# Splitting a read into quarters, a fourth gather in flight, two stops of GpSimd, and a new order in a DLRM kernel

## Chip, cores and metric

The kernel runs on one core of one Trainium2 chip. The metric is the device time in microseconds; the time before is the median of 3 runs.

## What is computed

For each of 2048 samples, 26 embedding rows of 64 floats are gathered (one per table). A dense vector of 256 floats is given too. `LN` is a layer norm with scale and shift.

```
e = stack(tbl_f[ids[:, f]])                  # 2048 x 26 x 64
x = LN(dense @ Wd.T)                         # 2048 x 128
y = LN(e @ Ws.T)                             # 2048 x 26 x 128
y = LN over 32 of (y mixed over n by Wsi)    # 2048 x 32 x 128
T = [x; y]                                   # 33 x 128 per sample
Z = T T^T, its 528 entries below the diagonal
z = LN(Zflat @ Wl.T), first 384 of 512
h = relu([z, dense] @ W1 + b1); h = relu(h @ W2 + b2); out = h @ W3
```

## The kernel before

All 26 tables are one table in HBM. The samples come in NB = 16 batches of SB = 128, a batch in UB = 4 units of 32 samples; units are counted through, k = 0 to 63 (four in a batch, so unit 8 is the first of batch 2, counted from 0). A unit needs 26 x 32 = 832 rows, in gathers of 128 rows of 256 bytes: 8 gathers for the first unit of a batch, 6 for each of the others (PAIRS = 4, 3, 3, 3), 416 in all. Every engine has its order of instructions written out by hand, with semaphores, in a loop over batches (`body(i, n)`, with the steps j = 0 to 3 inside). The loop has two rounds more than batches, since the stages of one unit are spread over several steps.

**GpSimd** issues the gathers (L441), in the order of the units. `rows` has room for four units; before the first gather of unit k it waits for rows_ready of unit k - 4. UNDER_WAY = 3 is the number of gathers on the way: a gather waits until the third before it in the same unit has landed.

**TensorE** (PE) has in a step: transposes of the rows just gathered (`p_t`, L505), the mixing by Wsi of the unit before (`p_u`, L527 and L530), the squared norms (`p_q`, L541, from `et`, which is ACT's copy of `p_t`), the projection of the unit before (`p_y`, L575 to L585), and the products T T^T of the unit before that (`p_z`, L602, 64 matmuls). Step 3 adds the transposes of the packed products (`zc`, L565 and L570) and the 15 layer matmuls with Wl (L469 to L474), step 0 the norm's transposes and half of the first hidden layer (L452), step 1 the other half, step 2 the second hidden layer (L639), step 3 the output (L553).

**ACT** copies `et` (L740), `ut_high` (L748), squares y (L783), copies `zs` (L788), takes roots (L791 is `y_sd`), and has the relus (L707, L710). In step 3 it packs `zb` into `zc` (L733, L735) ahead of `et`. **DVE** (VectorE) has `ut_low` (L987), the row norms (L992 to L1002, the last of which sets rows_ready), sums and scales of y (L1020 to L1033), the parts of the layer norm (L966 to L973), and `zt_high`/`zt_low` of the packed products.

**SP** issues the DMAs. After each unit it stores `zs`, a quarter of the batch's products, to a scratch tensor in HBM (L381). In step 1, after both halves are stored, it reads the whole batch back with the samples turned onto the partitions (L390): four DMAs of 32 partitions each, in pieces of 34 floats (136 bytes), 4096 pieces in all.

The last batches have no units behind them. There (n = NB and NB + 1) the order is written out by hand: layer, norm and hidden layers of batch 14 in round NB, of batch 15 in round NB + 1.

Of the kernel before, what the change touches and what calls it, by code (L numbers as in the profile page):

```python
# [19 lines left out]
D = 64  # L20
E = 128
# [22 lines left out]
UNDER_WAY = 3  # L44
# [60 lines left out]
def dlrm_kernel(nc, a):  # L105

    scratch = nc.dram_tensor("products", (NB, 128, GB, SLOTS), F32, kind="Internal").ap()
    with ExitStack() as ctx:
# [177 lines left out]
        zb_in = sem("zb_in")  # L286
# [17 lines left out]
        h1_half_done = sem("h1_half_done")  # L304
# [44 lines left out]
        def _(sp):  # L349
# [75 lines left out]
        def _(pool):  # L425

            for n in range(NB):
                for j in range(UB):
# [7 lines left out]
                    for g in range(2 * PAIRS[j]):  # L436
                        if g >= UNDER_WAY:

# [8 lines left out]
        def _(pe):  # L447

            def hidden_1(n, m, chunks, out, start=True, stop=True):
# [6 lines left out]

            def turn_z_hat(i):
# [5 lines left out]
            def layer_matmuls(i, n):  # L463
# [4 lines left out]
                for c in range(KC):  # L468
                    nc.tensor.matmul(p_b[:], zt_high[:, c, :], wk_low[:, c, :], start=c == 0, stop=False)  # L469
                for c in range(KC):  # L470
                    nc.tensor.matmul(p_b[:], zt_high[:, c, :], wk_high[:, c, :], start=False, stop=False)  # L471
                pe.wait_ge(zt_low_ready, 2 * i)
                for c in range(KC):
                    last = nc.tensor.matmul(p_b[:], zt_low[:, c, :], wk_high[:, c, :], start=False, stop=c == KC - 1)  # L474
                last.then_inc(l_done, 1)
# [18 lines left out]
            def body(i, n):  # L494
                units, layer, top = stages(n)
                for j in range(UB):
# [52 lines left out]
                    if j == 3 and top and n < NB:  # L549
# [5 lines left out]
                        last.then_inc(out_done, 1)  # L555
                    if j == 3 and layer:
# [14 lines left out]
                    if lag1:  # L571

                        after(pe, y_ready, k - 1)
                        for h in range(2):
                            nc.tensor.matmul(p_y[:, 512 * h:512 * h + 512], bias_w[D * h:D * h + D, :],  # L575
                                             bias_c[D * h:D * h + D].rearrange("r s c -> r (s c)"),
                                             start=True, stop=False)
                        pe.wait_ge(ut_high_ready, k)
                        for w in (wy_low, wy_high):
                            for h in range(2):  # L580
                                nc.tensor.matmul(p_y[:, 512 * h:512 * h + 512], w[D * h:D * h + D, :],
                                                 ut_high[D * h:D * h + D, :], start=False, stop=False)
                        pe.wait_ge(ut_low_ready, k)
                        for h in range(2):
                            last = nc.tensor.matmul(p_y[:, 512 * h:512 * h + 512], wy_high[D * h:D * h + D, :],  # L585
                                                    ut_low[D * h:D * h + D, :], start=False, stop=True)
                        last.then_inc(y_done, 1)
                    if j == 0 and units:
# [54 lines left out]
                    if j == 0 and n == NB:  # L643

                        layer_matmuls(NB - 1, NB - 1)
                    if j == 1 and n == NB:

                        turn_z_hat(NB)
                        pe.wait_ge(dt_ready, 2 * NB)
# [4 lines left out]
                    if j == 2 and n == NB:  # L654

                        pe.wait_ge(h1_ready, 4 * (NB - 1))
                        for m in range(2):
                            for c in range(4):
                                last = nc.tensor.matmul(p_y[:, 512 + 128 * m:640 + 128 * m],
                                                        w2[:, c, 128 * m:128 * m + 128], h1[:, c, :],  # L660
                                                        start=c == 0, stop=c == 3)
                        last.then_inc(h2_done, 1)
                    if j == 3 and n == NB:

                        pe.wait_ge(h2_ready, 2 * (NB - 1))
                        for c in range(2):
                            last = nc.tensor.matmul(p_u[0:1, 256:384], w3[:, c:c + 1], h2[:, c, :], start=c == 0, stop=c == 1)
                        last.then_inc(out_done, 1)
# [3 lines left out]
                    if j == 0 and n == NB + 1:  # L672

                        for m in range(4):
                            hidden_1(NB + 1, m, (3, 4), p_y[:, 512 * (m // 2) + 128 * (m % 2):512 * (m // 2) + 128 * (m % 2) + 128],
                                     start=m % 2 == 0, stop=False)
                        turn_z_hat(NB + 1)
                        pe.wait_ge(hz_ready, NB)
                        for m in range(4):
                            last = hidden_1(NB + 1, m, (0, 1, 2),  # L680
                                            p_y[:, 512 * (m // 2) + 128 * (m % 2):512 * (m // 2) + 128 * (m % 2) + 128],
                                            start=False, stop=m % 2 == 1)
                            if m % 2 == 1:
                                last.then_inc(h1_half_done, 1)
                    if j == 2 and n == NB + 1:

                        pe.wait_ge(h1_ready, 4 * NB)
                        for m in range(2):
                            for c in range(4):
                                last = nc.tensor.matmul(p_q[:, 128 * m:128 * m + 128],  # L690
                                                        w2[:, c, 128 * m:128 * m + 128], h1[:, c, :],
                                                        start=c == 0, stop=c == 3)
                        last.then_inc(h2_done, 1)
# [10 lines left out]
        def _(act):  # L704
# [14 lines left out]
            def body(i, n):  # L719
                units, layer, top = stages(n)  # L720
                for j in range(UB):
                    k = UB * i + j
                    now, lag1, lag2 = present(n, j)
                    if j == 3 and top and n < NB:
# [3 lines left out]
                        relu_2(1, p_b)  # L728
                    if j == 3 and layer:
                        act.wait_ge(zb_in, 64 * i)  # L730
# [6 lines left out]
                    if now:  # L737
                        act.wait_ge(et_put, k + 1)
                        after(act, q_done, k)
                        nc.scalar.copy(et[:, 0:PAIRS[j], :].rearrange("d m r -> d (m r)"), p_t[:, 0:128 * PAIRS[j]]  # L740
                                       ).then_inc(et_ready, 1)
                    if j == 0 and top and n < NB:
                        act.wait_ge(l_var_ready, i - 1)
                        nc.scalar.activation(l_sd[:], l_mv[:, 1:2], ACT.Sqrt, bias=eps_col[:]).then_inc(l_sd_ready, 1)
                    if lag1:
                        act.wait_ge(u_done, k)
                        after(act, y_done, k - 1)
                        nc.scalar.copy(ut_high[:], p_u[:]).then_inc(ut_high_ready, 1)  # L748
# [31 lines left out]
                    if lag1:  # L780
                        act.wait_ge(y_done, k)
                        after(act, y_summed, k - 1)
                        nc.scalar.activation(y_sq[:].rearrange("e b p -> e (b p)"), p_y[:], ACT.Square).then_inc(sq_ready, 1)  # L783
                    if lag2:
# [3 lines left out]
                        nc.scalar.copy(zs[:, j % 2].rearrange("r g c -> r (g c)"), p_z[:, 0:GU * SLOTS]).then_inc(zs_ready, 1)  # L788
                    if lag1:
# [21 lines left out]
                    if j == 2 and n == NB:  # L811

                        act.wait_ge(h1_done, NB - 1)
                        after(act, h2_done, NB - 2)
                        for m in range(4):
                            relu_1(m, p_y[:, 128 * m:128 * m + 128])
# [316 lines left out]
```

## Time and profile before

| | |
|---|---|
| Median of 3 runs | 603.82 us (601.9 to 608.78) |
| Profiled execution, its own time | 602.04 us |
| Its span, first to last instruction | 600.2 us |
| Mean granted TensorE clock | 0.972 |
| Busy: PE, DVE, ACT, GpSimd | 529.2, 443.2, 275.7, 400.3 us |
| Gathers | 416 |

The span is from the first to the last instruction of the profiled execution; its own time holds 1.8 us besides. Busy time doesn't count the issue time that stands before a DMA instruction.

### The profile page before, as it was taken

The numbers are of one execution on the slowest core, as the hardware profiler recorded it, in microseconds if no ns is written. First come the engines' busy times: TensorE is split into PE (matmuls) and PEld (weight loads), VectorE is DVE, ScalarE is ACT, GpSimd is POOL, SyncE is SP. The second block draws the span as 40 slices with busy tenths as digits, with TensorE's granted clock in tenths as the row PEclk, the third lists the DMA queues.
The fourth block names the chain that finished last, engine by engine and source line by source line (L and its number), as shares of the span: only waits on it lengthen the run. The fifth ranks groups of instructions, "written<-read, shape, count | busy, mean of one in ns | idle before, by whom it ended". The sixth has DMA issues, their size and how long they took to land.

```text
span 600.2 us, 18465 instructions
## 1 busy us (share of the span) xinstructions
PE 529.2 (88%) x7293; PEld 444.0 (74%) x7293; DVE 443.2 (74%) x862; ACT 275.7 (46%) x647; POOL 400.3 (67%) x420
## 2 busy tenths in 40 slices
PE   2588779899898989899998999898989989998776
PEld 1465558788687878787886878787877868787565
DVE  5387888678787878687886878787887868787601
ACT  0125444545454454546454454636445544645221
POOL 6677777776776777676777777677777777773000
PEclk9889889999999999899998999999999999999889
DMA  3534251515133151515152251515151341515020
GB/s 89 150 115 117 46 85 41 91 46 90 35 69 64 45 89 36 89 45 88 34 83 50 47 88 34 89 44 91 44 90 35 65 69 45 88 38 71 29 39 2
DMA packets 96281, 39.03 MB, mean 65 GB/s; under 512 B 76289, under 2 KB 88193, under 8 KB 96257
## 3 DMA queue, kind: packets, MB, share of 16 engines
q1 hardware_dynamic: 82946, 25.06, 22.5%
q0 software_dynamic: 13312, 13.66, 11.8%
q8 instruction: 15, 0.25, 0.2%
q14 instruction: 8, 0.07, 0.0%
HBM read 29.76 MB, written 8.92 MB: 64 GB/s over the span
## 4 chain that ended last, share of the span: by engine, by line
POOL 29%; PE 21%; DMA 16%; issue 16%; DVE 10%; ACT 5%; SPq 2%; POOLq 0%; ACTq 0%; DVEq 0%
POOL rows L441 29%; DMA rows<-in_table,index 8%; DMA zb<-products 5%; PE p_u L530 2%; PE p_q L541 2%; PE p_b L469 2%; DMA products<-zs 2%; PE p_z L602 2%; PE p_b L471 2%; SPq L390 2%; PE p_b L474 2%; PE p_y L452 2%; ACT y_sq L783 1%; DVE var_e L995 1%; DVE prod L992 1%
## 5 line engine op out<-in xcount | busy, mean ns | idle before, releaser
L441 POOL DMA_INDIRECT rows<-in_table,index x416 | 400.0, 962 | 145.8 <-issue 117.7
L530 PEld LDWEIGHTS p_u<-wsi_c,rows_n 128*128 128x128 f32 x512 | 83.9, 196 | 2.9
L1033 DVE TENSOR_TENSOR feat<-p_y,y_rs 128x1024 f32<-128x1024 f32 x64 | 78.4, 1225 | 9.1 <-DVE y_rs L1030 3.7
L1020 DVE TENSOR_REDUCE y_sum<-y_sq 128x32 f32<-128x1024 f32 x64 | 78.0, 1218 | 8.9 <-ACT y_sq L783 4.6
L530 PE MATMUL p_u<-wsi_c,rows_n 128*128 128x192 f32 (+4 forms) x512 | 83.2, 307 | 0.0
L541 PE MATMUL p_q<-gram,et 128*128 128x128 f32 x416 | 63.6, 294 | 20.6 <-ACT et L740 20.6
L987 DVE TENSOR_TENSOR ut_low<-p_u,ut_high 128x512 fp32r<-128x512 f32 x64 | 44.1, 689 | 42.3 <-ACT ut_high L748 42.3
L541 PEld LDWEIGHTS p_q<-gram,et 128*128 128x128 f32 x416 | 55.1, 202 | 24.0 <-ACT et L740 23.8
L783 ACT ACTIVATE y_sq<-p_y 128x1024 f32<-128x1024 f32 x64 | 64.7, 1011 | 8.0 <-PE p_y L585 7.9
L602 PEld LDWEIGHTS p_z<-feat 128*32 128x32 f32 x4096 | 46.9, 110 | 18.9 <-issue 14.5
L602 PE MATMUL p_z<-feat 128*32 128x34 f32 x4096 | 56.5, 200 | 0.2
L748 ACT CAST ut_high<-p_u 128x512 fp32r<-128x512 f32 x64 | 37.5, 586 | 40.0 <-PE p_u L530 39.7
L740 ACT COPY et<-p_t 128x512 f32<-128x512 f32 (+1 forms) x64 | 32.2, 504 | 51.2 <-PE p_t L505 51.1
L775 ACT ACTIVATE sd_e<-var_g 128x8 f32<-128x8 f32 (+1 forms) x64 | 13.3, 208 | 89.6 <-DVE var_g L997 84.3
L505 PE MATMUL p_t<-eye,rows 128*128 128x128 f32 x208 | 35.1, 284 | 17.9 <-DMA rows<-in_table,index 17.8
L791 ACT ACTIVATE y_sd<-y_sum,eps_col 128x32 f32<-128x32 f32 x64 | 20.6, 322 | 63.1 <-DVE y_sum L1020 63.1
L452 PE MATMUL p_b<-hz,w 128*128 128x128 f32 x336 | 49.5, 283 | 0.0
L452 PEld LDWEIGHTS p_b<-hz,w 128*128 128x128 f32 x336 | 41.9, 191 | 1.2
L505 PEld LDWEIGHTS p_t<-eye,rows 128*128 128x128 f32 x208 | 25.6, 146 | 22.6 <-issue 20.5
L992 DVE TENSOR_TENSOR prod<-p_q,rows 128x512 f32<-128x512 f32 (+1 forms) x64 | 37.2, 582 | 5.7 <-PE p_q L541 5.6
L1002 DVE TENSOR_TENSOR rows_n<-rows,rs_e 128x512 f32<-128x512 f32 (+1 forms) x64 | 37.8, 591 | 2.2
L995 DVE TENSOR_REDUCE var_e<-prod 128x8 f32<-128x512 f32 (+1 forms) x64 | 37.5, 587 | 2.2
(140 smaller groups left out, 859.3 us busy)
## 6 DMA issues: line engine op xcount, KB each, us to landing
products<-zs SPq DMA_DIRECT2D x64, 136.0 KB
zb<-products SPq DMA_DIRECT2D x64, 136.0 KB
rows<-in_table,index POOLq DMA_INDIRECT x416
dense_x<-in_dense SPq DMA_DIRECT2D x16, 128.0 KB
wl<-in_Wl_rows SPq DMA_DIRECT2D x1, 1280.0 KB, 6.9
w<-in_W SPq DMA_DIRECT2D x2, 512.0 KB
masks<-in_masks SPq DMA_DIRECT2D x1, 960.0 KB, 7.0
w1z<-in_W SPq DMA_DIRECT2D x1, 768.0 KB, 4.5
```

What stands on the lines that cost most here:

```text
L441: pool.indirect_dma_start(out=rows[:, j, g, :], out_offset=None, in_=a["table"], in_offset=bass.IndirectOffsetOnAxis(ap=index[:, n, t, g % ...
L452: last = nc.tensor.matmul(out, w1[:, c, 128 * m:128 * m + 128], hz[:, c, :] if c < 3 else dt_all[:, n - 2, c - 3, :], start=start and c == ...
L505: last = nc.tensor.transpose(p_t[:, 128 * m:128 * m + 128], rows[:, j, 2 * m:2 * m + 2, :].rearrange("r g d -> r (g d)"), eye[:])
L530: last = nc.tensor.matmul(p_u[:, NP * (lo - UH * of):NP * (hi + 1 - UH * of)], rows_n[:, t, :, :].rearrange("r h d -> r (h d)"), wsi_c[:, ...
L541: last = nc.tensor.matmul(p_q[:, 128 * m:128 * m + 128], et[:, m, :], gram[:], start=True, stop=True)
L602: last = nc.tensor.matmul(p_z[32 * s:32 * s + 32, SLOTS * g:SLOTS * g + SLOTS], f[:, 2:SLOTS], f, start=True, stop=True)
L783: nc.scalar.activation(y_sq[:].rearrange("e b p -> e (b p)"), p_y[:], ACT.Square).then_inc(sq_ready, 1)
L987: nc.vector.tensor_tensor(ut_low[:], p_u[:], ut_high[:].bitcast(F32), ALU.subtract).then_inc(ut_low_ready, 1)
L992: nc.vector.tensor_tensor(prod[:, 0:m].rearrange("r g d -> r (g d)"), p_q[:, 0:D * m], rows[:, j, 0:m, :].rearrange("r g d -> r (g d)"), A ...
L995: nc.vector.tensor_reduce(var_e[:, 0:m], prod[:, 0:m], AX, ALU.add).then_inc(var_summed, 1)
L1020: nc.vector.tensor_reduce(y_sum[:], y_sq[:], AX, ALU.add).then_inc(y_summed, 1)
L1033: nc.vector.tensor_tensor(feat[:, (j - 1) % UB, :, 2:SLOTS], p_y[:].rearrange("e (b p) -> e b p", p=NP), y_rs[:].unsqueeze(2).to_broadcast ...
```

## The change

- UNDER_WAY is 4.
- GpSimd waits, before the third gather of unit k, until p_q of unit k - 2 is done (q_done at k - 1), and before the fifth, until p_z of unit k - 4 is done (z_done at k - 3).
- The read of the products is by quarters: four DMAs of 8 partitions after each store, 16 in a batch. Quarters 0 and 1 are read in step 3 of their own batch (after zc_ready of the batch before), 2 and 3 in steps 0 and 1 of the next. For the last batch, two of the DMAs of quarter 3 are issued by ACT.
- ACT copies et first in every step; in step 3, packing comes after relu_2, et and ut_high.
- PE's p_y comes before the transposes of zc in step 3.
- In the last two rounds: the last unit's y is computed in the banks p_t and p_q, its ut_high and ut_low are moved forward; the layer matmuls of batch 14 are split (ten before, five after the z of the last unit but one); the relus of batch 14 are on DVE, those of batch 15 half on ACT, half on DVE; batch 15's first hidden layer has four banks, of which the part with the dense input is computed early; half of batch 14's second hidden layer stands ahead of batch 15's layer matmuls.
- The loops of ACT and DVE have the last batch written out, as PE's has.

The diff, cut to its core:

```diff
-UNDER_WAY = 3
+UNDER_WAY = 4
...
+            def read_quarter(of, quarter, rows=range(SQ)):
+                sp.sem_inc(read_begun, 1)
+                for s in rows:
+                    at = 32 * s + GU * quarter
+                    sp.dma_start(plain[at:at + GU],
+                                 scratch[of, 32 * s:32 * s + 32, GU * quarter:GU * quarter + GU, :].rearrange("p g c -> g p c")
+                                 ).then_inc(zb_in[quarter], 16)
...
-                    if j == 1 and layer:
-                        for m in range(2):
-                            sp.wait_ge(z_stored[m], 32 * i)
-                        sp.sem_inc(read_begun, 1)
-                        for s in range(SQ):
-                            sp.dma_start(plain[32 * s:32 * s + 32],
-                                         scratch[i - 1, 32 * s:32 * s + 32, :, :].rearrange("p g c -> g p c")
-                                         ).then_inc(zb_in, 16)
+                        if j < 2 and n < NB:
+                            sp.wait_ge(z_stored[j % 2], 32 * i)
+                            read_quarter(of, quarter)
+                        if (n, j) == (NB, 1):
+                            sp.wait_ge(z_stored[0], 32 * NB)
+                            read_quarter(NB - 1, 2)
+                            sp.wait_ge(z_stored[1], 32 * NB)
+                            read_quarter(NB - 1, 3, range(2))
+                        if j == 3:
+                            if layer:
+                                sp.wait_ge(zc_ready, 2 * i)
+                                sp.sem_inc(read_begun, 1)
+                            for m in range(2):
+                                sp.wait_ge(z_stored[m], 32 * i + 16)
+                                read_quarter(of, m)
...
                     for g in range(2 * PAIRS[j]):
+                        if g == 2:
+                            after(pool, q_done, k - 1)
+                        if g == 4:
+                            after(pool, z_done, k - 3)
                         if g >= UNDER_WAY:
```

On ACT (l_sd and ut_high move up in the same way, ahead of the packing):

```diff
+                    if now:
+                        act.wait_ge(et_put, k + 1)
+                        after(act, q_done, k)
+                        nc.scalar.copy(et[:, 0:PAIRS[j], :].rearrange("d m r -> d (m r)"), p_t[:, 0:128 * PAIRS[j]]
+                                       ).then_inc(et_ready, 1)
                     if j == 3 and top and n < NB:
                         act.wait_ge(h2_done, i - 1)
                         after(act, out_done, i - 2)
                         relu_2(0, p_b)
                         relu_2(1, p_b)
...
                     if j == 3 and layer:
-                        act.wait_ge(zb_in, 64 * i)
+                        for quarter in range(UB):
+                            act.wait_ge(zb_in[quarter], 64 * i)
...
-                    if now:
-                        act.wait_ge(et_put, k + 1)
...
```

On PE, in the last rounds:

```diff
+                    if j == 0 and n == NB:
+                        layer_matmuls(NB - 1, NB - 1, (0, 1))
                     if lag2:
-                        pe.wait_ge(y_ready, k - 1)
+                        pe.wait_ge(y_ready, UB * NB + 1 if (n, j) == (NB, 1) else k - 1)
...
                     if j == 0 and n == NB:
-                        layer_matmuls(NB - 1, NB - 1)
+                        layer_matmuls(NB - 1, NB - 1, (2,))
                     if j == 1 and n == NB:
+                        pe.wait_ge(dt_ready, 2 * NB)
+                        for m in range(2):
+                            hidden_1(NB + 1, m, (3, 4), h1_banks[m], stop=False)
                         turn_z_hat(NB)
+                        pe.wait_ge(zs_ready, UB * NB)
+                        for m in range(2, 4):
+                            hidden_1(NB + 1, m, (3, 4), h1_banks[m], stop=False)
```

## Rows read from the trace of the kernel before

**Rows 1.** The page's costly groups: the gathers, and PE's matmuls into p_q

```profile
L441 POOL DMA_INDIRECT rows<-in_table,index x416 | 400.0, 962 | 145.8 <-issue 117.7
L541 PE MATMUL p_q<-gram,et 128*128 128x128 f32 x416 | 63.6, 294 | 20.6 <-ACT et L740 20.6
```

**Rows 2.** The waits of GpSimd: us in total, times, longest

```profile
POOL rows L441 <- issue: 117.7, 386, 0.3
POOL rows L441 <- DMA rows<-in_table,index: 24.5, 27, 1.8
```

**Rows 3.** Timeline of GpSimd: start, duration, what, idle before it

```profile
78.34 0.95 POOL L441 DMA_INDIRECT rows<-in_table,index  x1 [0.30 <-issue]
...
316.43 0.94 POOL L441 DMA_INDIRECT rows<-in_table,index  x1 [1.76 <-DMA rows<-in_table,index]
...
503.10 0.94 POOL L441 DMA_INDIRECT rows<-in_table,index  x1 [0.30 <-issue]
```

**Rows 4.** Timeline of PE in the steps of units 1, 6, 16, 17 and 56

```profile
26.94 0.87 PE L505 MATMUL p_t<-eye,rows 128*128 128x128 f32 x3 [5.41 <-DMA rows<-in_table,index]
...
77.72 1.00 PE L602 MATMUL p_z<-feat 128*32 128x34 f32 x64
...
159.69 0.60 PE L505 MATMUL p_t<-eye,rows 128*128 128x128 f32 x4
...
168.02 0.49 PE L505 MATMUL p_t<-eye,rows 128*128 128x128 f32 x3
...
498.77 1.02 PE L602 MATMUL p_z<-feat 128*32 128x34 f32 x64
```

**Rows 5.** Windows: busy of each engine, granted clock (PEclk), DMA share

```profile
126.80:159.70 32.90, 31.23 (x455) 26.46 (x454) 26.41 (x52) 16.90 (x40) 23.70 (x26) 1.00 0.37 63
...
225.50:260.20 34.70, 32.51 (x455) 27.51 (x454) 26.42 (x51) 16.96 (x40) 25.36 (x27) 0.95 0.37 62
...
249.00:252.00 3.00, 0.95 (x4) 0.95 (x5) 1.13 (x2) 2.31 (x4) 2.02 (x3) 0.82 0.17 36
252.00:255.50 3.50, 3.50 (x21) 2.30 (x19) 2.56 (x8) 1.05 (x3) 2.71 (x3) 0.67 0.15 28
```

**Rows 6.** Timeline of all engines in step 3 of a batch

```profile
249.17 1.24 ACT L733 COPY zc<-zb 128x576 f32<-128x576 f32 x1 [0.75 <-DMA zb<-products]
...
250.52 0.48 ACT L740 COPY et<-p_t 128x384 f32<-128x384 f32 x1
...
251.05 1.65 PE L541 MATMUL p_q<-gram,et 128*128 128x128 f32 x6 [2.19 <-ACT et L740]
```

**Rows 7.** Chain of work before that: store and read of the products

```profile
239.86 2.22 DMA products<-zs
...
244.27 4.88 DMA zb<-products
```

**Rows 8.** Timeline of SP's queue: the four issues of that read

```profile
242.29 2.59 SPq L390 DMA_DIRECT2D zb<-products  x4
```

**Rows 9.** The chain that ended last, from the last gather on

```profile
545.38 4.47 DMA rows<-in_table,index
...
567.17 0.71 PE p_z L602 x57
...
570.70 6.34 PE p_y L452 x40
...
580.97 1.12 ACT zc L733
...
587.71 0.71 DVE l_stat L966
...
591.10 2.96 PE p_y L452 x24
594.06 0.02 issue
594.08 0.64 ACT h L707 x2
```

**Rows 10.** Timeline of PE after the last gather: the last unit's y

```profile
560.00 0.50 PE L575 MATMUL p_y<-bias_c,bias_w 64*128 64x512 f32 x2 [2.70 <-DVE feat L1033]
```

More of the change, by code:

```diff
@@ L285, in dlrm_kernel @@
         xt_ready = sem("xt_ready")
-        zb_in = sem("zb_in")
+        zb_in = [sem(f"zb_in{quarter}") for quarter in range(UB)]
         read_begun = sem("read_begun")
@@ L447, in _, with y_bank @@
         def _(pe):
+            def y_bank(n, h):
+                return p_y[:, 512 * h:512 * h + 512] if n < NB else (p_t, p_q)[h][:]
             def hidden_1(n, m, chunks, out, start=True, stop=True):
@@ L455, in hidden_1, with hidden_2 @@
                 return last
+            h1_banks = (p_t[:, 0:128], p_q[:, 0:128], p_z[:, 0:128], p_u[:, 0:128])
+            def hidden_2(m, out):
+                for c in range(4):
+                    last = nc.tensor.matmul(out, w2[:, c, 128 * m:128 * m + 128], h1[:, c, :], start=c == 0, stop=c == 3)
+                return last
             def turn_z_hat(i):
@@ L467, in layer_matmuls @@
                     pe.wait_ge(top_ready, 1)
[L468 to L475, printed above, removed]
+                if 0 in parts:
+                    for c in range(KC):
+                        nc.tensor.matmul(p_b[:], zt_high[:, c, :], wk_low[:, c, :], start=c == 0, stop=False)
+                if 1 in parts:
+                    for c in range(KC):
+                        nc.tensor.matmul(p_b[:], zt_high[:, c, :], wk_high[:, c, :], start=False, stop=False)
+                if 2 in parts:
+                    pe.wait_ge(zt_low_ready, 2 * i)
+                    for c in range(KC):
+                        last = nc.tensor.matmul(p_b[:], zt_low[:, c, :], wk_high[:, c, :], start=False, stop=c == KC - 1)
+                    last.then_inc(l_done, 1)
             pe.wait_ge(first_in, 16 * N_FIRST)
@@ L653, in body @@
                         last.then_inc(h1_done, 1)
-                    if j == 2 and n == NB:
+                    if j == 3 and n == NB:
                         pe.wait_ge(h1_ready, 4 * (NB - 1))
[L657 to L668, printed above, removed]
+                        hidden_2(0, p_y[:, 512:640])
                     if j == 3 and layer and n != NB - 1:
@@ L728, in body @@
                         relu_2(1, p_b)
+                    if j == 0 and top and n < NB:
+                        act.wait_ge(l_var_ready, i - 1)
+                        nc.scalar.activation(l_sd[:], l_mv[:, 1:2], ACT.Sqrt, bias=eps_col[:]).then_inc(l_sd_ready, 1)
+                    if lag1 and n < NB:
+                        act.wait_ge(u_done, k)
+                        after(act, y_done, k - 1)
+                        nc.scalar.copy(ut_high[:], p_u[:]).then_inc(ut_high_ready, 1)
                     if j == 3 and layer:
-                        act.wait_ge(zb_in, 64 * i)
+                        for quarter in range(UB):
+                            act.wait_ge(zb_in[quarter], 64 * i)
                         act.wait_ge(sum_put, i)
@@ L782, in body @@
                         after(act, y_summed, k - 1)
-                        nc.scalar.activation(y_sq[:].rearrange("e b p -> e (b p)"), p_y[:], ACT.Square).then_inc(sq_ready, 1)
+                        if n < NB:
+                            nc.scalar.activation(y_sq[:].rearrange("e b p -> e (b p)"), p_y[:], ACT.Square).then_inc(sq_ready, 1)
+                        else:
+                            for h, of in enumerate((p_t, p_q)):
+                                nc.scalar.activation(y_sq[:, UH * h:UH * h + UH].rearrange("e b p -> e (b p)"), of[:], ACT.Square
+                                                     ).then_inc(sq_ready, 1)
                     if lag2:
@@ L788, in body @@
                         nc.scalar.copy(zs[:, j % 2].rearrange("r g c -> r (g c)"), p_z[:, 0:GU * SLOTS]).then_inc(zs_ready, 1)
+                    if j == 3 and n == NB - 1:
+                        act.wait_ge(u_done, UB * NB)
+                        act.wait_ge(y_done, UB * NB - 1)
+                        nc.scalar.copy(ut_high[:], p_u[:]).then_inc(ut_high_ready, 1)
                     if lag1:
```

155 lines of the change are left out of this document (86 added, 69 removed).

## The prediction

> **What bounds the kernel now.** I read the page's table of costly groups first. GpSimd's 416 gathers lead it: 400.0 us of work and 145.8 us of gaps [rows 1], which with the first start at 3.4 us fill the time up to the last gather. The reader is to see there that the gap in front of almost every gather is "issue": GpSimd is not waiting, it simply takes so long between two gathers. The waits of GpSimd split it [rows 2]: 386 gaps of 117.7/386 = 0.305 us, and 27 waits of 24.5 us in all for an older gather's landing. Only a landing wait beyond the usual 0.305 us can be won: 24.5 - 27 x 0.305 = 16.3 us. The rest, 416 x (0.962 + 0.305) = 527 us, stays whatever the data do.
>
> Next, the place of these waits. One of 1.76 us stands before the gather at 316.43 [rows 3], 27 in 16 batches is less than two a batch, and the longest is 1.8 us [rows 2]. They fall into the time in which the previous batch's products are read back: after the read's last issue at 244.27 it takes 4.88 us to land [rows 7].
>
> Third, TensorE, by batch windows [rows 5]. A batch of four units takes 32.9 us at full clock, of which PE is busy 31.2, and 34.7 us where the granted clock averages 0.95. GpSimd needs 26 x 1.267 = 32.9 us without stalls, 33.9 with them. The two are near each other, so a gain on GpSimd is worth something only if TensorE gets faster too. It waits 20.6 us for et, about 1.4 a batch [rows 1], and the timeline shows why: ACT waits for the read, copies zc at 249.17, copies et only at 250.52, and PE's p_q waits 2.19 us until 251.05 [rows 6]. What is left is 32.9 - 1.4 = 31.5 us a batch.
>
> Last, the end: the last gather lands at 549.85, and 50 us follow of which nothing is GpSimd's [rows 9].
>
> **Four gathers under way.** A gather now waits for the one four before it, so each landing may be one period (1.25 us) later before it stalls. The longest wait is 1.8 us, 0.3 of it usual; 1.5 - 1.25 leaves 0.2 us in the worst places, nothing in the others. Gain 16.3 at most; I take 16.
>
> **Reads by quarters.** Sixteen DMAs of 8 rows in place of four of 32 rows; the bytes and the 136-byte pieces are the same. On SP's queue four issues took 2.59 us [rows 8], and ahead of them is a store of 2.22 us [rows 7]. At 0.65 us for one issue, 16 are 10 us of a 33 us batch. SP now also waits for its own store three times a batch (2.2 us each) and for zc_ready; behind it are queued only the next store and dense_x's load. The tightest stretch is the beginning of a batch: store 2.2 + eight issues of 0.65 = 7.4 us, inside PE's first step of 168.02 - 159.69 = 8.3 us [rows 4]. Cost nothing; should it not fit, the next store slips by the excess and zc with it. The last quarter has a fourth of the pieces, so I put its landing at 2 us after the last issue (the bound above is the 4.88 us of a whole read, below it the 2.22 us of a store [rows 7]); zc can be had some 2 us earlier.
>
> By the Trainium skill (DMA: Bandwidth & Descriptors, section on why a DMA increments its semaphore by 16) a DMA's slowest dimension decides over how many of the 16 DMA engines it is spread, so that reads of 8 rows would use eight engines, where 32 rows use all. No row of before shows a read of 8 rows. By it the pieces crowd on half of the engines, which is a rival below.
>
> **et ahead of the packing.** ACT's copy of et (0.48 us) goes ahead of relu_2, the wait for the read, and zc (1.55 us); ut_high goes ahead of zc as well. PE loses its 1.4 us wait a batch. zc_ready moves back by the two copies, about 1 us, and by as much as the read comes earlier it moves forward. y's matmuls (1.5 us), now ahead of the transposes of zc, cover that. What they no longer cover is the time from the transposes to the layer matmuls: there only z's 64 matmuls (0.8 us) lie beside ACT's zt_high (0.6 us) and DVE's two small ones; between 0 and 0.7 us of PE a batch, I take 0.3. PE: 31.8 us a batch, below GpSimd's 32.9, so this term is worth nothing by itself; it is what lets the 16 us through.
>
> There is a second effect. Over 249 to 252 us PE is idle most of the time, and after it the granted clock is 0.67 on the average, a stretch at 1.2 instead of 2.4 GHz [rows 5]. The Trainium skill has this as a rule (TensorE: Matmul & The Clock Gate, Part 1: an idle engine falls to half rate, and activity releases it), and the trace agrees. Without the et wait most of these drops should go, and the 34.7 us batches with them.
>
> **Two stops of GpSimd.** Before a unit's third gather it now waits until the q of two units before is done, before its fifth until z of four units before is done. Behind it are queued the remaining gathers, and everything. Waits in themselves cost nothing: gathers with and without one have the same 0.30 us gap [rows 3]. Late in the run the stops are met early: the fifth gather of unit 58 starts at 503.10 and the z it would wait for ended at 498.77 + 1.02 = 499.79, 3.3 us before [rows 3, 4]; that is the smallest margin I find in the last 20 units. PE's first step of 8.3 us [rows 4] stands against six gathers of 7.6 us, so PE can fall 0.7 us behind a landing there, and 2.6 us are left. Early it is otherwise: PE begins unit 1 at 26.94, when its gathers have landed [rows 4], and lags from there, as DVE prepares weights between the units. The z for unit 8's fifth gather ends at 77.72 + 1.00 = 78.72 and the gather starts at 78.34 [rows 3, 4]. Both now move by about the one long stall before unit 1 is complete (1.8 us at most), so the stop holds GpSimd by about 0.5 us here. In the batches after it PE gains on GpSimd by 1.1 us each, more where a drop of the clock goes. Cost 0.5 (bounds 0, the stop met early, and 3, if PE's lag in batches 2 and 3 grows by one more et wait and a drop).
>
> So the last gather ends 16 - 0.5 = 15.5 us earlier, and lands in about 4.2 instead of 4.47 us, as no whole read is in flight [rows 9]. Sum: 15.8.
>
> **The last two batches.** Times are kept on before's scale. The last unit's y waited 2.70 us for feat at 560.00 [rows 10]; in banks of its own it starts when ut_high is there, about 2 us earlier. Its z ended at 567.17 + 0.71 = 567.88, after the layer matmuls of batch 14 [rows 9]; it now ends at about 565.7, since y_sd on ACT stands behind the copy of the z before it. Then zs 0.4, store 2; on SP quarter 2's four reads and two of quarter 3 (3.4 us, partly beside the store), the other two on ACT; landing 2: zb at 572. zc, which began at 580.97 behind the relus of batch 14 [rows 9], can begin then, as DVE has these. h1 of batch 14 (570.70, 6.34 us [rows 9]) starts 2 us earlier and takes 4.9 us if the clock stays up: PE is free for zc's transposes at 573.5, when zc is done (573.7). The transposes (1.0), one half of h2 (1.05) and the layer matmuls (3.75) end at 579.7, where before DVE's l_stat started at 587.71 [rows 9]: 8.0 us earlier. Behind it the same chain (l_stat to h1 at 591.10, h1 2.96 us), with relus on two engines, where two in a row took 0.64 us, once for h1 and once for h2 [rows 9]: another 0.5. Gain 8.5; bounds 4 (the clock at half over h1 and the layer, 1.7 each, and reads that land 1 us later) and 10.
>
> **The sum.** 602.04 - 15.8 - 8.5 = 577.7 against the profiled execution's own time (span 600.2). The median of the runs, 603.82, stands 1.8 us higher, so I forecast 578.
>
> **Rivals.** (a) PE takes GpSimd's place. If the interval before the layer matmuls costs its 0.7 us and a drop of the clock is left in each third batch (1.8 us by 34.7 against 32.9), PE needs 31.5 + 0.7 + 0.6 = 32.8, on a par with GpSimd, and the stops then pass each delay on to the gathers; half of the 16 us are lost: 586. For it: the rates are that near. Against: the drops follow et waits. 0.12. (b) The quarter reads still delay the gathers, the two back to back as much as the whole read did and for longer than the fourth slot gives. If GpSimd stalls half as much as before, 8 us are lost: 586. For: the read's 4.88 us [rows 7]. Against: eight issues spread over 5 us feed the same pieces more slowly. 0.10. The Trainium skill's rule on the spread over engines (the page and section above), under which 8 rows keep to half of them, would bring this about. (c) The end gives only 2 to 3 us, because it is bound by the chain store, read, copy: 584. 0.08. (d) Slower. The stops lock GpSimd to PE in every batch: PE's step with the layer matmuls is the longest, its z is last, and a late z holds the gathers that feed the next step, which makes the next z late. It decides once PE falls 2.6 us behind the landings in every batch; to lose all of 24.3 us and 6 more it must hold GpSimd by 1.9 us in each of 16. Against: the margin of 3.3 us. 0.03. (e) The stops have no effect and the change is only a tidier order with 1 or 2 us of gain, since landing waits move to the stops: 600. 0.04.
>
> **How the numbers follow.** The forecast itself, 573 to 583, has 0.63. 80% reach from 571, where the tail gives 10, the stops nothing, and the median lies at the profile's level, less the early hold and the third clock drop, to 587 with (a), (b) and (c). A change under 1% (6 us) can't be told from none: faster 0.93, same 0.04, slower 0.03.
>
> **What would show it.** GpSimd's landing waits under 3 us in all; waits for q and z of at most 1 us in all, before unit 10; p_q's waits for et under 5 us; batches of 32.9 us and clock 1.00; the last gather's end near 531; 42 us from PE's last p_t to the end. I am wrong if stops take over 5 us, or p_b's layer matmuls wait for zt over 0.7 us a batch.

## The result, and the profile after

The changed kernel takes 586.81 us (median of 10 runs, 584.45 to 589.96) against 604.3 us before (601.21 to 610.72); the ratio is 0.9705, 95% interval 0.9666 to 0.9744. That is 17.5 us less, where 25.8 were forecast: inside the range of 571 to 587, at its very end, and outside the 573 to 583 of the forecast itself.

The profiled execution after has a span of 589.7 us and an own time of 591.5 us, 4.7 above the median of its runs, while the one before lay 2.3 below its own. The two profiles therefore show 10.5 us of the 17.5, and I read them for the mechanism, not for the sum.

The page's costly groups after, those that answer to [rows 1]:

```profile
L465 POOL DMA_INDIRECT rows<-in_table,index x416 | 400.3, 962 | 143.1 <-issue 117.1
...
L580 PE MATMUL p_q<-gram,et 128*128 128x128 f32 x416 | 61.8, 289 | 2.3 <-ACT et L762 2.3
```

The waits for et have gone from 20.6 to 2.3 us, as was meant. But the gaps of GpSimd are 143.1 us, where they were 145.8: next to nothing has changed there. Its waits, which answer to [rows 2] (us in total, times, longest):

```profile
POOL rows L465 <- issue: 117.1, 380, 0.9
POOL rows L465 <- DMA rows<-in_table,index: 20.3, 31, 2.2
...
POOL rows L465 <- PE p_z L648: 1.7, 1, 1.7
```

31 waits for landings instead of 27, the longest longer than before, although each gather now waits for the fourth before it and not the third. 20.3 - 31 x 0.305 = 10.8 us are stalls beyond the usual gap; before it was 16.3. The timeline shows the stop at the start, and where unit 8's fifth gather and the last gather of all stand; these were at 78.34 [rows 3] and 545.38 [rows 9]:

```profile
45.30 0.94 POOL L465 DMA_INDIRECT rows<-in_table,index  x1 [1.71 <-PE p_z L648]
...
81.03 0.94 POOL L465 DMA_INDIRECT rows<-in_table,index  x1 [0.75 <-DMA rows<-in_table,index]
...
542.95 0.94 POOL L465 DMA_INDIRECT rows<-in_table,index  x1 [0.30 <-issue]
```

So the last gather starts 2.4 us earlier, not 15.5. TensorE now waits 30.1 us for gathers, where it waited 17.8 us before. Its waits also show the cost that I had put at 0.3 us a batch, for zt_low ahead of the layer matmuls, and one for zc:

```profile
PE p_t L544 <- DMA rows<-in_table,index: 30.1, 20, 5.2
...
PEld p_a L625 <- ACT zc L783: 8.1, 14, 3.4
...
PE p_b L506 <- DVE zt_low L1080: 5.1, 12, 0.6
```

The chain from the last unit's transposes to the end, which answers to [rows 9]:

```profile
546.31 0.43 PE p_t L544 x3
...
557.87 0.71 PE p_z L648 x55
...
560.97 0.79 PE p_z L648 x56
...
565.49 5.17 DMA zb<-products
570.70 0.04 issue
...
572.39 0.66 PE p_a L625 x4
...
577.74 0.71 DVE l_stat L1013
...
587.65 0.25 ACT y_row L748
```

The end, from the start of the last unit's transposes, takes 589.7 - 546.2 = 43.5 us. Before, those transposes started at 550.09, and the end took 600.2 - 550.1 = 50.1 us:

```profile
550.09 0.52 PE L505 MATMUL p_t<-eye,rows 128*128 128x128 f32 x3 [1.73 <-DMA rows<-in_table,index]
```

Why do gathers still wait? The windows of one microsecond show the two kernels while products are read. In each row the last two numbers but one are the granted clock and the DMA share. First before, where one read of 4096 pieces is on the way:

```profile
245.00:246.00 1.00, 1.00 (x28) 0.96 (x20) 0.69 (x3) 0.82 (x2) 0.70 (x2) 1.00 1.45 127
246.00:247.00 1.00, 1.00 (x11) 1.00 (x11) 0.87 (x2) 0.58 (x2) 0.41 (x1) 1.00 1.48 133
```

Then after, where two quarters, 2048 pieces, are read back to back:

```profile
288.00:289.00 1.00, 1.00 (x5) 0.58 (x4) 1.00 (x1) 0.00 (x0) 0.69 (x2) 1.00 0.56 84
...
290.00:291.00 1.00, 1.00 (x10) 0.96 (x8) 0.22 (x2) 0.78 (x2) 0.69 (x2) 1.00 0.89 65
291.00:292.00 1.00, 1.00 (x10) 1.00 (x8) 0.81 (x2) 0.17 (x1) 0.88 (x1) 1.00 0.85 59
292.00:293.00 1.00, 1.00 (x11) 0.83 (x11) 0.56 (x1) 0.99 (x4) 0.15 (x1) 1.00 0.85 65
```

(Shares above 1 come from packets that overlap on an engine.) The share is 0.6 of what it was, and it lasts: from the first issue at 286.78 DMA is busy until 294, 7 us for half of the pieces, where the whole read took 6.9 us, from 242.29 to 249.15. The eight issues themselves take only 3.93 us, so it is not they that stretch it. A gather that started at 288.44 took 5.67 us to land:

```profile
286.78 3.93 SPq L374 DMA_DIRECT2D zb<-products  x8
```

```profile
288.44 5.67 DMA rows<-in_table,index
```

That is more than four gathers' time of 5.0. The gather that waits for it is the fourth behind it, at 294.38; the one ahead of that waits in the same way for the gather of 287.20:

```profile
292.85 0.94 POOL L465 DMA_INDIRECT rows<-in_table,index  x1 [0.96 <-DMA rows<-in_table,index]
294.38 0.94 POOL L465 DMA_INDIRECT rows<-in_table,index  x1 [0.59 <-DMA rows<-in_table,index]
```

### The profile page after: what moved, and what is told of

It reads as the page before. It is cut to its first block, busy times and chain, and to the rows that moved or that the text cites. A ratio compares the mean times of both kernels' runs of the same rounds, so it can differ in the third digit from the quotient of the medians.

```text
span 589.7 us, 19080 instructions
## 1 busy us (share of the span) xinstructions
PE 523.6 (89%) x7293; PEld 438.7 (74%) x7293; DVE 446.0 (76%) x872; ACT 271.4 (46%) x639; POOL 400.5 (68%) x420
## 3 DMA queue, kind: packets, MB, share of 16 engines
q0 software_dynamic: 13312, 13.66, 13.2%
## 4 chain that ended last, share of the span: by engine, by line
POOL 40%; issue 20%; DMA 19%; PE 12%; DVE 6%; ACT 1%; SPq 1%; POOLq 0%; ACTq 0%; DVEq 0%
POOL rows L465 40%; DMA rows<-in_table,index 18%; PE p_u L569 2%; PE p_b L506 1%; PE p_b L509 1%; PE p_z L648 1%; DMA zb<-products 1%; PE p_t L544 1%; PE p_b L480 1%; PE p_b L513 1%; PE p_q L580 1%; DVE var_e L1042 1%; DVE prod L1039 1%; DVE ut_low L1034 1%; PE p_u L566 1%
## 5 line engine op out<-in xcount | busy, mean ns | idle before, releaser
L465 POOL DMA_INDIRECT rows<-in_table,index x416 | 400.3, 962 | 143.1 <-issue 117.1
L1107 DVE TENSOR_TENSOR feat<-p_y,y_rs 128x1024 f32<-128x1024 f32 x63 | 77.2, 1225 | 8.6 <-DVE y_rs L1103 3.4
L1034 DVE TENSOR_TENSOR ut_low<-p_u,ut_high 128x512 fp32r<-128x512 f32 x63 | 43.5, 690 | 40.6 <-ACT ut_high L775 40.4
L580 PE MATMUL p_q<-gram,et 128*128 128x128 f32 x416 | 61.8, 289 | 2.3 <-ACT et L762 2.3
L544 PE MATMUL p_t<-eye,rows 128*128 128x128 f32 x208 | 35.3, 284 | 30.6 <-DMA rows<-in_table,index 30.1
L544 PEld LDWEIGHTS p_t<-eye,rows 128*128 128x128 f32 x208 | 24.4, 145 | 38.1 <-DMA rows<-in_table,index 27.0
L836 ACT ACTIVATE y_sd<-y_sum,eps_col 128x32 f32<-128x32 f32 x64 | 20.6, 322 | 65.0 <-DVE y_sum L1089 65.0
```

The source lines that it names most:

```text
L465: pool.indirect_dma_start(out=rows[:, j, g, :], out_offset=None, in_=a["table"], in_offset=bass.IndirectOffsetOnAxis(ap=index[:, n, t, g % ...
L544: last = nc.tensor.transpose(p_t[:, 128 * m:128 * m + 128], rows[:, j, 2 * m:2 * m + 2, :].rearrange("r g d -> r (g d)"), eye[:])
L580: last = nc.tensor.matmul(p_q[:, 128 * m:128 * m + 128], et[:, m, :], gram[:], start=True, stop=True)
L1034: nc.vector.tensor_tensor(ut_low[:], p_u[:], ut_high[:].bitcast(F32), ALU.subtract).then_inc(ut_low_ready, 1)
L1107: nc.vector.tensor_tensor(feat[:, (j - 1) % UB, :, 2:SLOTS], p_y[:].rearrange("e (b p) -> e b p", p=NP), y_rs[:].unsqueeze(2).to_broadcast ...
```

## Experiments

Two theories stood at the start. A: a read with 8 destination rows keeps to half of the DMA engines, as the Trainium skill has it (DMA: Bandwidth & Descriptors, section on why a DMA increments its semaphore by 16); the gathers' packets queue behind it there. B: contention goes by the pieces read, whatever their spread. All times are medians, and each ratio is to the kernel before, run beside it. "Stalls" are the landing waits of GpSimd less the usual 0.305 us each.

**Halves instead of quarters**: 16 destination rows in a read, 8 DMAs a batch.

```diff
-                    at = 32 * s + GU * quarter
-                    sp.dma_start(plain[at:at + GU],
+                    at = 32 * s + 16 * half
+                    sp.dma_start(plain[at:at + 16],
```

> Changed kernel with the reads in two halves of 16 rows (8 DMAs a batch) in place of quarters of 8 rows. Theory A (reads of 8 rows keep to eight DMA engines, and this is why 31 gathers still waited 20.3 us for landings): the landing waits beyond the usual 0.3 us fall from 11 us to under 4, mean time of a 136-byte packet falls from 27 to about 19 ns, and the time falls by 5 to 8 us, to about 580. Theory B (contention goes by the total of pieces, whatever the spread): waits and time as in the changed kernel, 587 within 2 us.

Measured: 580.07 us, ratio 0.961 (0.9576 to 0.9645). Its waits for landings:

```profile
POOL rows L460 <- DMA rows<-in_table,index: 12.2, 35, 1.1
```

12.2 - 35 x 0.305 = 1.5 us of stalls are left of 10.8. The mean 136-byte packet took 23.0 ns (27.2 in the changed kernel, 19.2 before), so it came back only half of the way that A expected. The stalls and the time are what A expected.

**The read whole, in step 1, as before**; all else changed.

```diff
-                            for m in range(2):
-                                sp.wait_ge(z_stored[m], 32 * i + 16)
-                                read_quarter(of, m)
+                    if j == 1 and layer:
+                        for m in range(2):
+                            sp.wait_ge(z_stored[m], 32 * i)
+                        for s in range(SQ) if n < NB else range(2):
+                            sp.dma_start(plain[32 * s:32 * s + 32],
...
```

> Changed kernel with the products read whole in step 1 as before (four DMAs of 32 rows), all else as changed. Theory A: with the fourth gather on the way the whole read stalls GpSimd by little (two waits of 1.5 us become 0.2 us), time 580 to 584; its end is about 2 us longer than with quarters, since the last read is the whole. Theory B: the whole read is the worse crowd, GpSimd stalls at least as much as in the changed kernel, 588 or more.

Measured: 583.94 us, 0.9669 (0.9633 to 0.9705), with stalls for landings of 14.2 - 40 x 0.305 = 2.0 us. So the unsplit read is no worse than the quarters: with the fourth gather under way it stalls GpSimd hardly at all. Theory B, which expected 588 or more, does not hold. A had expected an end 2 us longer than with quarters, and that missed: the end is 42.8 us here and 43.5 there. The split into quarters has thus bought nothing that these runs show.

**The fourth gather alone**, on the kernel before.

```diff
-UNDER_WAY = 3
+UNDER_WAY = 4
```

> Kernel before with UNDER_WAY = 4 alone. Theory A: the landing waits fall from 24.5 us to about 10 (0.3 us each left), but TensorE keeps its 1.4 us wait for et a batch, so that rows come free later and GpSimd waits for rows_n instead: time 597 to 600. Theory C (the waits for landings were the only bound): 16 us less, 588. If it is 603, the fourth gather is worth nothing by itself.

Measured: 599.24 us, 0.9929 (0.9891 to 0.9967). The landing waits are nearly gone, 1.3 us where the expectation had 10, and only 4.3 us are won. Its GpSimd waits, TensorE's waits for et, its last gather and its last p_t:

```profile
POOL rows L441 <- DVE rows_n L1002: 4.7, 6, 2.2
...
POOL rows L441 <- DMA rows<-in_table,index: 1.3, 4, 0.4
```

```profile
PE p_q L541 <- ACT et L740: 28.1, 18, 2.4
```

```profile
530.55 0.94 POOL L441 DMA_INDIRECT rows<-in_table,index  x1 [0.30 <-issue]
```

```profile
546.78 0.49 PE L505 MATMUL p_t<-eye,rows 128*128 128x128 f32 x3
```

GpSimd starts its last gather 15 us earlier than before [rows 9], but TensorE comes to it only at 546.78, 3.3 us earlier. Taken alone on the kernel before, the fourth gather brings 4.3 of its 16 us, as TensorE is the slower one then. No run has et alone on that kernel; what each is worth with lighter reads follows below.

**The changed kernel once more**, for a second profile.

No edit.

> The changed kernel once more, for a second profile: the first had an own time of 591.5 us, 4.7 above the median of its runs. Expected 585 to 588; if GpSimd's last gather ends 3 to 4 us earlier than 543.9 us, the spread between runs lies in the gathers, else in the end.

Measured: 591.08 us in that one execution, with a span of 589.2. GpSimd's landing waits were 13.6 us in 23 times, which is 6.6 us of stalls and not 10.8; in the kernel without stops below it is 12.2. So the stalls of one profile are good to a few us only. Its last gather ended 4.3 us earlier than in the first profile, and the end was 47.3 us long instead of 43.5; in one of the page's 40 slices there the granted clock is 0.7. The spread thus lies in both. Why the profiled executions of this kernel are near 591 and its other runs at 584 to 590 stays open.

**The pair.** Two kernels that issue 16 DMAs of 256 pieces at the same points of a batch (those of the halves). One has 16 rows by half of the pieces:

```diff
+                    for p in (0, 16):
+                        sp.dma_start(plain[at:at + 16, p:p + 16, :],
+                                     scratch[of, 32 * s + p:32 * s + p + 16, 16 * half:16 * half + 16, :].rearrange("p g c -> g p c")
```

> Reads in two halves of a batch, at the same points as in the kernel with halves, but 16 DMAs a batch, each of 16 rows by half of the pieces (256 pieces each). Theory A (the number of destination rows sets how many DMA engines take part): as the kernel with halves, 580 to 582, landing waits beyond the usual gap under 3 us, a 136-byte packet 19 to 23 ns. Theory D (the number of DMAs is what costs): as the changed kernel, 586 to 588.

The other has 8 rows by all of the pieces:

```diff
+                    for g in (0, 8):
+                        sp.dma_start(plain[at + g:at + g + 8],
+                                     scratch[of, 32 * s:32 * s + 32, 16 * half + g:16 * half + g + 8, :].rearrange("p g c -> g p c")
```

> The same points in time and the same 16 DMAs of 256 pieces a batch, but each of 8 rows by all of the pieces. Theory A: landing waits come back, 136-byte packets at 27 ns or more, 586 to 592. Theory D: the same time as its twin with 16 rows.

Measured: 16 rows 578.28 us, 0.9571 (0.9529 to 0.9613); 8 rows 607.46 us, 1.0054 (1.0021 to 1.0088). The kernel with 8 rows varied most, from 598.34 to 611.79, and its profiled execution is the 598.34, 5 us below the next. So 3.4 to 5% lie between two kernels that move the same bytes in the same number of DMAs at the same points, and the rows below stand for the smaller difference. They are the page's rows for the queues of SP (q1) and ACT (q10) (packets, MB, share of 16 engines) and GpSimd's waits, first with 16 rows:

```profile
q1 hardware_dynamic: 84930, 24.93, 20.1%
...
q10 hardware_dynamic: 1088, 0.14, 0.2%
```

```profile
POOL rows L461 <- DMA rows<-in_table,index: 6.4, 21, 0.3
...
POOL rows L461 <- PE p_z L644: 4.0, 4, 2.0
```

then with 8:

```profile
q1 hardware_dynamic: 82914, 24.93, 28.0%
...
q10 hardware_dynamic: 1056, 0.14, 0.3%
```

```profile
POOL rows L461 <- DMA rows<-in_table,index: 27.0, 39, 2.2
```

With 16 rows the stalls are 6.4 - 21 x 0.305 = 0, with 8 rows 27.0 - 11.9 = 15.1 us. A 136-byte packet took 15.9 ns against 26.9. The pair differs also in the pieces for each row, 16 against 32; the kernel with halves has 32 pieces for each of 16 rows, and its stalls are 1.5 us. So A is shown in what it says of times: the number of rows decides, the number of DMAs doesn't.

The trace has no names of engines, but it has two counts that speak for half of them. ACT's four DMAs have 1024 pieces; the other packets on q10, of 4 bytes, are 64 with 16 rows and 32 with 8, so 16 and 8 for each DMA. SP's 252 DMAs differ in the same way: 84930 - 82914 = 2016 = 252 x 8. And of the 136-byte packets at most 16 are ever under way at once with 8 rows, in this kernel as in the changed one, where it was 32 before. Both fit 8 engines, with one packet of 4 bytes for each DMA and two pieces at a time on every engine.

Rows are not all of it. The changed kernel reads 8 rows too and takes 586.81 us, 3.5% less by the ratios than this kernel with 8 rows. It reads in fours and eights after each store and not in two lots of eight DMAs. That difference has no experiment of its own.

**Without the stops**, the changed kernel.

```diff
-                        if g == 2:
-                            after(pool, q_done, k - 1)
-                        if g == 4:
-                            after(pool, z_done, k - 3)
```

> Changed kernel without GpSimd's two stops a unit. Theory S (the stops hold GpSimd only at the start, 1.4 to 2.4 us there): the last gather ends up to 2 us earlier, time 585 to 587, not distinguishable from the changed kernel. Rival (the stops lock GpSimd to TensorE all along): 580 or less. Rival (the stops keep gathers out of the way of reads): slower, 590 or more.

Measured: 587.94 us, 0.9686 (0.9622 to 0.975). Not to be told from the changed kernel; the interval is too wide for the 2 us in question.

**The end alone**: three gathers, no stops, whole read, et behind the packing.

```diff
-UNDER_WAY = 4
+UNDER_WAY = 3
...
-                        for quarter in range(UB):
-                            act.wait_ge(zb_in[quarter], 64 * i)
+                        act.wait_ge(zb_in[0], 64 * i)
...
                         nc.scalar.copy(zc[:, NK * NP:].rearrange("b (k p) -> b k p", p=NP), slot_first[:, 0:2, :]
                                        ).then_inc(zc_ready, 1)
+                    if now:
+                        act.wait_ge(et_put, k + 1)
...
```

> Changed kernel with three gathers under way, no stops, the products read whole in step 1, and ACT's et behind the packing, all as before; what stays of the change are the last two rounds and p_y ahead of zc's transposes. From the last p_t to the end 50.1 us before and 43.5 in the changed kernel's profile. If the end is worth 6.5 to 8 us: 596 to 598. If it is worth only 2 to 3: 601. GpSimd's landing waits should be those of before, about 24 us.

Measured: 595.32 us, 0.9876 (0.9827 to 0.9925), 7.5 us less than before. Its last p_t, with a span of 592.4 us:

```profile
550.00 0.52 PE L521 MATMUL p_t<-eye,rows 128*128 128x128 f32 x3 [2.14 <-DMA rows<-in_table,index]
```

It starts where it did before, and 42.4 us follow it, where 50.1 did. The end is worth 7.7 us in the profile and 7.5 in the medians, with an interval of 4.5 to 10.5. That is less than half of what the change gave; the other 10 us came with all the rest together.

**From the kernel with 16 rows, one part taken back at a time.** First et, with l_sd and ut_high, behind the packing:

```diff
-                    if now:
-                        act.wait_ge(et_put, k + 1)
...
                                        ).then_inc(zc_ready, 1)
+                    if now:
+                        act.wait_ge(et_put, k + 1)
...
```

> The fastest so far (reads of 16 rows, 578.3 us), with ACT's et, l_sd and ut_high put back behind the packing. Theory E (et ahead is what lets TensorE follow GpSimd): TensorE waits some 20 us for et again, GpSimd ends as early or waits for rows_n, time 588 to 592. Rival (with the earlier read, zc no longer delays et, so the order is worth nothing): 578 to 580.

Measured: 588.74 us, 0.9736 (0.9701 to 0.9771): 10 us for this order of ACT. GpSimd's waits are of a kind that no other run has in such number:

```profile
POOL rows L461 <- PE p_z L644: 11.2, 20, 2.0
POOL rows L461 <- PE p_q L576: 10.2, 7, 2.0
POOL rows L461 <- DMA rows<-in_table,index: 9.1, 30, 0.3
```

and TensorE again waits for et:

```profile
PE p_q L576 <- ACT et L772: 27.1, 18, 3.0
```

That looks like the locking of rival (d): once TensorE is slow, 27 stops take 21.4 - 27 x 0.305 = 13.2 us from GpSimd. What of it the stops cost in time is not shown, as no run has this order without them, and a TensorE that waits 27.1 us for et could set the pace by itself.

Second, three gathers under way:

```diff
-UNDER_WAY = 4
+UNDER_WAY = 3
```

> Reads of 16 rows, three gathers under way. With the fourth needed: landing waits beyond the usual gap come back in part, 5 to 10 us, time 584 to 588. If the lighter reads alone cured them: 578 to 580.

Measured: 585.65 us, 0.9689 (0.9662 to 0.9716), with 21.6 - 43 x 0.305 = 8.5 us of stalls: the fourth gather is worth 7 us here.

So with reads of 16 rows either one brings something without the other. Against the end alone (0.9876), which has neither of them nor these reads nor the stops, the fourth gather without et gives 8.5 us, et without the fourth gather 11.3, and both 18.4 (0.9736, 0.9689 and 0.9571, each step good to 3 or 4 us). That is close to a sum.

Third, no stops, by the same edit as above:

> Reads of 16 rows without the two stops. The stops held GpSimd by 2.8 us in all in the profile with them; without, 576 to 578, if TensorE follows. Rival (the early lead of GpSimd is of no use, since TensorE sets the pace there): the same as with them, 578.

Measured: 574.37 us, 0.9513 (0.9489 to 0.9538), against 0.9571 with them: the stops cost 3.5 us here, good to about 3, as the two intervals just touch. No kernel of the study is faster. GpSimd has no stall left:

```profile
POOL rows L455 <- issue: 126.2, 414, 0.3
POOL rows L455 <- DVE index L881: 3.1, 1, 3.1
POOL rows L455 <- DMA rows<-in_table,index: 0.3, 1, 0.3
```

**p_y behind zc's transposes**, as before, on that fastest kernel:

```diff
-                    if lag1:
-                        if n < NB:
-                            after(pe, y_ready, k - 1)
...
                         nc.tensor.transpose(p_b[:, PACK:PACK + 128], zc[:, 512:640], eye[:]).then_inc(pack_done, 1)
+                    if lag1:
+                        if n < NB:
+                            after(pe, y_ready, k - 1)
...
```

> The fastest so far (reads of 16 rows, no stops, 574.4 us), with p_y behind the transposes of zc again. Theory Y (p_y ahead covers zc, which now comes later): TensorE waits for zc more, by 1 to 1.5 us a batch, against 5.3 us less of waits for zt_low; GpSimd sets the pace and has 1 us a batch of room, so 575 to 580. Rival (the place of p_y is neutral): 574 within 1 us.

Measured: 575.9 us, 0.9535 (0.9507 to 0.9564), not to be told from 0.9513. TensorE's weight loads for the transposes wait longer for zc, 17.0 us against 7.1, and the 5.3 us for zt_low are gone:

```profile
PEld p_a L594 <- ACT zc L773: 17.0, 15, 1.2
```

The expectation said 1 to 1.5 us more a batch; it is 0.6. GpSimd sets the pace, so the difference costs next to nothing.

## Why the prediction was right or wrong

**The bound.** GpSimd's issue rate with TensorE just behind: right. On the kernel before, the fourth gather alone gives little (0.9929), and with reads of 16 rows and no stops the two bring what was computed: the last gather ends at 529.1 us, where the time of 416 gathers without stalls, 527 us, and the start at 3.4 give 530. That a gain on GpSimd is worth something only with a faster TensorE was put too strongly: the fourth gather without et ahead gave 4.3 us on the kernel before, and with the lighter reads of 16 rows about 8.5.

**Four gathers under way, 16 us.** This term failed, and the step at fault is the one under "Reads by quarters" that set the price of the reads at nothing. I had put the stalls left at 0.2 us in the worst places, from landings as they were with the whole read. But the landings themselves grew: 5.67 us for a gather beside two quarters. 10.8 of 16.3 us stayed in the first profile and 6.6 in the second. The rule of the Trainium skill that I had cited there (8 rows keep to eight engines) did bear on the result. I had given the rival built on the same effect, (b), 0.10 and 586 us; 586.8 came. My argument against it, that issues spread over 5 us feed the pieces more slowly, compared the feed with the rate of all engines. The eight issues took 3.93 us, and the pieces 7.

**Quarters arrive early.** Right in steady state: zc is packed without waiting for the read, except at the end, where ACT waited 6.5 us for it. There I had put the landing at 2 us after the last issue, and it was 5.17. On the forecast's scale zb was late: it was complete 24.5 us after the start of the last unit's transposes (570.7 - 546.2), where 572 - 549.9 = 22.1 was forecast. SP's issues, six in 3.2 us, gave little of it back; six at the 0.65 us that I had measured would be 3.9, and not the 3.4 that I wrote.

**et ahead.** Right as to its two sides: waits for et 20.6 to 2.3 us, mean clock 0.972 to 0.980. It is worth 10 us where GpSimd no longer stalls. In the changed kernel much of it lay idle, as TensorE waited 30.1 us for gathers instead. The wait before the layer matmuls was 5.1 us in 12 batches, 0.4 each, near the 0.3 taken. The wait for zc, 8.1 us in 14 times, of which one is 3.4, I had counted as covered by p_y.

**The stops, 0.5 us.** Too small. They took 1.4 us beyond the gap in the changed kernel's profile, 2.8 with 16 rows, and about 3.5 us of time there. The one such wait in the changed kernel is at 45.30, before the fifth gather of unit 4; at unit 8, for which I had worked it out, there is none. The margin later on did hold as long as et stayed ahead: with 16 rows too no stop after 100 us is waited for. For the gap of 0.30 us with and without a wait I had named two gathers that both have one; the runs bear the statement out, as 414 gaps of the kernel without stops have 126.2/414 = 0.305 us.

**The last two batches, 8.5 us.** 6.6 in the profile, 7.7 with the end alone, ratio for that 0.9876. The mechanism is as described; the last z ended at 561.76, 15.5 us after the last unit's first transposes at 546.2, where I had 565.7 - 549.9 = 15.8. Behind it the landing of the read took 3.2 us more than I had put. From zb to l_stat it was 577.7 - 570.7 = 7.0 us, where 579.7 - 572 = 7.7 was forecast, and the relus gave the 0.5 that they were to give.

**The sum.** The terms add up to 15.8 + 8.5 = 24.3 us. With the median of 603.82 that is 579.5; I wrote 578, which leaves out the 1.8 us that I had just named, so 1.5 of the 25.8 us had no term. Against the medians 24.3 - 17.5 = 6.8 us of the terms are missing. The two profiles, which show only 10.5, lack 13.8: 10.5 by landings beyond the 0.3 left to them, 0.9 by the stops beyond their 0.5, 1.9 by the end, and half a us with no name. The range reached to 587 only for the rivals at 584 to 586, of which (b) is what happened; that the median lies 0.2 us inside it is luck.

The check on the step at fault is the kernel with reads of 16 rows. It differs from the changed one in its reads alone (their rows and their points in a batch), its stalls are 0, its last gather ends at 532.7 and 42.0 us follow its last p_t; 578.28 us came.

**The signs.** GpSimd's landing waits were to be under 3 us and were 20.3; the waits for q and z 1 us at most, and 1.7; the last gather's end 531, and 543.9; the end 42 us, and 43.5. The waits for et (2.3, under 5) and the clock (1.00 in 11 of 12 stretches of a batch's length between 126.8 and 526 us) came as forecast.

## What to carry to other kernels

Before a transfer is split, look at how many destination rows each part has, not only at its bytes: here reads of 8 rows cost 3.4 to 5% of the kernel against reads of 16 rows of the same size and number. Where two resources run at nearly the same rate, price the relief of one with the other as it is, and run each alone: here either gave part of the gain. A stop that ties the faster to the slower can pass delays of the slower on to it. Price a transfer by its effect on the others that are on the way, and take a rule that speaks against the change into the main sum when no row shows the new shape.

## What the runs showed that was not expected

- 16 rows by 16 pieces are faster than either neighbour: 15.9 ns for a 136-byte packet, against 19.2 for 32 rows by 32 pieces in the kernel before and 23.0 for 16 rows by 32 pieces. The packets' times fit pieces that stand less in each other's way: while any are under way there are 7.9 on the average, against 16.6 in the kernel before and 13.8 with halves. What thins them out, no run separates.
- Without a stall GpSimd's 416 gathers still take 525.6 us (529.1 - 3.5): 0.959 us each and 0.305 us between two. The fastest kernel stands on this floor, and 41.6 us follow its last p_t.
- Splitting the read was not needed for its purpose: whole, with all else changed, the kernel takes 583.94 us and its end is no longer.
